# Causal attention on one core: where the value products stand between the fills of the second score pass

### What does this kernel compute?

```python
def _L1_attn_ref(x, Wk, Wq, Wv, Wo, bo, kln_g, kln_b, qln_g, qln_b):
    # HEADS = 16, HEADSIZE = 8
    k = jnp.einsum('bte,fe->btf', x, Wk).reshape(B, T, HEADS, HEADSIZE)
    q = jnp.einsum('bte,fe->btf', x, Wq).reshape(B, T, HEADS, HEADSIZE)
    v = jnp.einsum('bte,fe->btf', x, Wv).reshape(B, T, HEADS, HEADSIZE)
    k = _layernorm(k, kln_g, kln_b) * E ** (-0.25)
    q = _layernorm(q, qln_g, qln_b) * E ** (-0.25)
    dot = jnp.einsum('bihd,bjhd->bhij', q, k)
    dot = jnp.where(causal, -jnp.inf, dot)
    att = jax.nn.softmax(dot, axis=-1)
    out = jnp.einsum('bhij,bjhd->bihd', att, v).reshape(B, T, E)
    return jnp.einsum('bte,fe->btf', out, Wo) + bo
```

### What was edited?

Steps 11 to 23 are the steps with both passes full that come after the opening's side work (`NG` = 3, `LAG` = 4, `STEPS` = 24). In these, TensorE does the first of the two fills of the second pass, then the value products, then the second fill. In all other steps the order stays. The other engines' programs are the same.

```diff
+        FULL_STEPS = range(2 * NG + LAG + 1, STEPS)
...
-                    second_pass(fills_b(s))
+                    between = 1 if s in FULL_STEPS else 2
+                    second_pass(fills_b(s)[:between])
                     if s in V_AT:
                         values(*V_AT[s])
+                    second_pass(fills_b(s)[between:])
```

### What does the profiler show before the change?

One profiled execution on the slowest core, in us unless ns is written; L12 is line 12 of the kernel. 1 busy time (PEld: TensorE's weight loads), 2 busy tenths in 40 slices (PEclk: granted clock), 3 DMA queues, 4 the chain that ended last, 5 costly groups with the idle time before them and its releaser, 6 DMA issues.

```text
span 1011.5 us, 19081 instructions
## 1 busy us (share of the span) xinstructions
PE 861.2 (85%) x6808; PEld 527.5 (52%) x6808; DVE 629.2 (62%) x1650; ACT 516.8 (51%) x1090; POOL 465.1 (46%) x497
## 2 busy tenths in 40 slices
PE   6876998899858888899988679987998588889998
PEld 3553776467635444444635447763676344444445
DVE  5988785678688665330269877846785886662202
ACT  3325786478645564542142257764776455655311
POOL 4767881388532322210167678813884324222101
PEclk9999999999987698799989989999999887998999
DMA  9101110011000000000000010100110000000000
GB/s 350 79 2 25 25 28 2 22 28 29 1 1 1 1 1 1 1 1 21 12 13 2 2 32 18 28 2 22 28 29 1 1 1 1 1 1 1 1 21 21
DMA packets 11630, 21.62 MB, mean 21 GB/s; under 512 B 1424, under 2 KB 6928, under 8 KB 11024
## 3 DMA queue, kind: packets, MB, share of 16 engines
q1 hardware_dynamic: 11248, 18.60, 6.3%
q10 hardware_dynamic: 288, 1.78, 0.5%
HBM read 11.87 MB, written 1.05 MB: 13 GB/s over the span
## 4 chain that ended last, share of the span: by engine, by line
PE 57%; DVE 20%; POOL 12%; issue 5%; ACT 4%; DMA 1%; POOLq 0%; SPq 0%; DVEq 0%; ACTq 0%
PE bank L844 11%; PE bank L392 10%; PE bank L755 4%; DVE arena L1245 4%; PE bank L652 3%; POOL arena L1789 3%; POOL arena L1799 3%; PE bank L834 3%; PE bank L604 3%; POOL arena L1804 2%; PE bank L511 2%; PE bank L741 2%; PE bank L722 2%; DVE arena L1087 2%; POOL arena L1758 2%
## 5 line engine op out<-in xcount | busy, mean ns | idle before, releaser
L392 PE MATMUL bank<-consts_sb,arena 128*128 128x128 f32 x1040 | 160.2, 295 | 76.8 <-DVE arena L1237 18.9
L392 PEld LDWEIGHTS bank<-consts_sb,arena 128*128 128x128 f32 x1040 | 123.7, 150 | 142.7 <-issue 64.1
L1395 ACT ACTIVATE arena<-bank 128x512 f32<-128x512 f32 (+2 forms) x300 | 143.6, 555 | 70.7 <-PE bank L392 27.8
L1706 POOL TENSOR_TENSOR rstd<-vareps,neghalf 128x1 f32<-128x1 f32 x96 | 53.0, 552 | 251.4 <-DVE vareps L903 251.4
L1245 DVE TENSOR_REDUCE arena<-bank 128x2 f32<-128x1024 f32 (+3 forms) x128 | 98.0, 818 | 43.5 <-PE bank L709 42.8
L1789 POOL TENSOR_TENSOR arena<-arena,neghalf 128x16 f32<-128x16 f32 x32 | 93.0, 2906 | 61.1 <-DVE arena L1089 61.0
L844 PE MATMUL bank<-arena,weights 128*128 128x512 f32 x256 | 111.9, 594 | 1.6 <-ACT arena L1674 1.6
L1856 POOL TENSOR_SCALAR_AFFINE_SELECT arena<-arena 128x256 f32<-128x256 f32 x128 | 51.2, 414 | 134.1 <-ACT arena L1614 131.6
L511 PE MATMUL bank<-weights,x_features 128*128 128x512 f32 x192 | 98.6, 627 | 13.5 <-DVE arena L1102 6.7
L1614 ACT ACTIVATE arena<-bank 128x1024 f32<-128x1024 f32 (+1 forms) x96 | 81.2, 880 | 23.2 <-PE bank L741 23.1
L1527 ACT ACTIVATE arena<-bank,arena 128x128 f32<-128x128 f32 x256 | 69.5, 383 | 36.2 <-DVE arena L1130 36.2
(11 more groups left out here) (178 smaller groups left out, 1623.2 us busy)
## 6 DMA issues: line engine op xcount, KB each, us to landing
arena<-arena SPq DMA_DIRECT2D x56, 130.0 KB, 2.3
weights<-wts_dram SPq DMA_DIRECT2D x1, 2824.0 KB, 19.4
weights<-wts_dram SPq DMA_DIRECT2D x1, 1817.0 KB, 13.4
weights<-wts_dram SPq DMA_DIRECT2D x1, 1561.0 KB, 9.5
arena<-x_dram SPq DMA_DIRECT2D x6, 256.0 KB, 3.2
consts_sb<-consts_dram ACTq DMA_DIRECT2D x1, 1226.5 KB, 6.7
out_dram<-x_inner SPq DMA_DIRECT2D x16, 64.0 KB, 1.5
consts_sb<-consts_dram SPq DMA_DIRECT2D x1, 768.0 KB, 4.7
```

The lines of the kernel that those rows point to most:

```text
L392: mm = pe.transpose(bank[:, i * P:(i + 1) * P], src, ident)
L1395: return act.activation(dst, src, ACT.Copy)
```

### How fast was the old version?

| what | us |
|---|---|
| median of three executions | 1014.27 (1001.8 to 1016.12) |
| profiled execution: time, span | 1013.27, 1011.5 |
| busy over the span: TensorE, VectorE, ScalarE, GpSimd | 861.2, 629.2, 516.8, 465.1 |
| value products (L755), 512 instructions | 53.4 |
| second pass (L741), 256 instructions | 46.2 |
| maxima (L1245), 128 instructions | 98.0 |
| second pass waiting for the maxima, 345 to 425 us (first pair) | 6.2 in 11 waits |
| granted clock, 345-365, 365-385, 385-405, 405-425 us | 0.84, 0.85, 0.98, 0.74 |
| granted clock, 850-870, 870-890, 890-910, 910-930 us | 1.00, 1.00, 0.95, 0.80 |

### What was predicted before the run?

The prediction took TensorE as the engine nearly always at work in the causal stage, with waits for VectorE's maxima. Winning 0.6 us per three steps, 5.2 us over 26 steps, took 1014.3 to 1009 us, range 999 to 1016.

### Faster or slower?

Faster: a run takes 1.3% less time than it did.

| | before | after |
|---|---|---|
| median of six executions each, us | 1013.63 (1001.8 to 1016.12) | 996.32 (994.22 to 1001.78) |
| ratio, with its 95% interval | | 0.9869 (0.9826 to 0.9911) |
| span of the profiled execution, us | 1011.5 | 995.6 |
| TensorE busy, us | 861.2 | 852.6 |
| mean granted clock of the profiled execution | 0.940 | 0.951 |

The kernel became faster by about 1.3%, between 0.9 and 1.7%. The two medians of the table alone have the ratio 0.983. The kernel before spreads widely from one execution to the next, and 31 more executions of it, run later beside the experiments, had the median 1009.95 us, against which 996.3 is 0.987.

What follows compares the result with a forecast made beforehand.

Steps and rivals of the forecast that it cites:

- The second fill of the second pass waits for the maxima of the step's first fill, and the values fit in that gap: Causal stage, TensorE: waiting for VectorE to free a bank pair costs 7.2 us in 14 waits, second pair; value products fill it.
- VectorE caps the longest gap: some 0.45 us of 0.82 can be won: Step at 878 us: maxima end at 881.18, next first pass already starts at 881.71, so 0.45 us is counted, not 0.82.
- The 0.36 us gap closes: First of the three steps' gaps before the second fill: counted as won in full, 0.36 us.
- In steps that open bank 7 the values wait 0.4 us for ScalarE's copy, a net loss of 0.2: Step at 882 us: moved values wait some 0.4 us for bank 7, about the 0.34 us to hide; counted as -0.2.
- Three steps win 0.6 us, 5.2 us in all: Causal stage: 0.36 + 0.45 - 0.2, about 0.6 us per three steps; over 26 steps in both pairs, 5.2 us.
- The clock, low in the first pair's stage and not in the second's, can shift the time by more than the change itself: Granted clock, low in parts of the first pair's causal stage: may shift the time by more than the change; no size given.

### Why was the prediction right in its direction and too small in its size?

**What was measured.** Putting the value products between the two fills made the kernel faster by 1.3% (0.9869, interval 0.9826 to 0.9911); the prediction had said 0.5%, 1009 us, with a range down to 999. It gave 0.95 to a change within 2%, which holds. The median of 996.3 us lies below the range; 0.9869 of 1014.27 us, 1001 us, lies inside it. Part of the distance to the median is the starting point: the prediction took its 0.5% off 1014.27 us, while 31 later executions of the kernel before had the median 1009.95.

**The main cause, in two parts.** In the causal stage of each pair 13 of the 24 steps, 11 to 23, were reordered. TensorE hardly stands idle any more before the second fill of the second score pass. That shortens the reordered steps by 3.8 us in each pair of sequences, 7.7 us in all: 3.4 us from step 11 to the maxima of step 23 (48.6 to 45.2 us, both at the full clock) and 0.4 us in step 23 (3.74 to 3.30). The rest of the 15.9 us between the profiled executions, some 8 us, goes with TensorE's clock: with the gaps closed it was granted the full 2.4 GHz in stretches where before it fell to 1.2 GHz (0.50 from 908 to 916 us). From the maxima of step 23 on, the mean clock rose from 0.82 and 0.81 to 0.93 and 1.00, and the two stretches became 3.1 and 3.8 us shorter, 0.4 us of each by step 23's own order; the reordered steps of the first pair won a further 2.1 us over those of the second, with the clock up from 0.93 to 1.00. These are single executions. Over all of them the medians 1009.95 and 996.3 us are 13.6 us apart, of which 7.8 remain at equal clock, so that an estimate of 6 us is left for the clock.

**That the idle gaps cost clock was shown by itself.** With the old order kept and only useless products put in the gaps of 0.82 and 0.34 us, the steps stayed 48.6 us long, but the clock in them was 1.00, the stretches behind them fell to 23.7 us, and the kernel took 1001.8 us against 1009.95 (0.9921, interval 0.9889 to 0.9954). Eight of its ten executions had a mean clock of 0.957, of 31 of the kernel before only three, and at equal clock it was no faster than that kernel. Work that computes nothing made the kernel faster, through the clock.

The Trainium skill, page "TensorE: Matmul & The Clock Gate", section "A second HAM failure mode: psum-queue depth-cycling", describes a kernel whose short idle times between groups of products, while it cycles through accumulator banks, made the clock swing between its two levels. By that rule closing the gaps should bring clock back, and the traces of the whole change agree: gaps of 0.36, 0.82 and 0.34 us in three steps, and a clock of 0.81 behind them that became 1.00. Closing the gaps in part did not do it: with the change in steps 18 to 23 alone the clock behind them was 0.82.

**Step by step.**

- *The second fill of the second pass waits for the maxima of the step's first fill, and the values fit in that gap*: right. Those waits fell from 7.2 us in 14 to 1.8 us in 5 in the second pair.
- *VectorE caps the longest gap: some 0.45 us of 0.82 can be won*: right as a mechanism. The next first pass now starts 0.15 us after the maxima it needs. The cap was tighter than counted: this kind of step went from 3.67 to 3.40 us, a gain of 0.27.
- *The 0.36 us gap closes*: right, and it gave 0.43 us (4.21 to 3.78).
- *In steps that open bank 7 the values wait 0.4 us for ScalarE's copy, a net loss of 0.2*: this was mis-sized. They waited 0.19 us, and the step won 0.22 us (3.62 to 3.40). With these steps alone put back to the old order they took 3.62 us again. The copy started at the moment the first fill did (871.81 against 871.85), just as before the change (882.31 against 882.37). The wait could have been estimated from these rows: the copy ended at 882.90, and the values, 0.43 us behind the first fill, would have come at 882.80, so about 0.1 us and not 0.4.
- *Three steps win 0.6 us, 5.2 us in all*: they won 0.92 of 11.50 us, and the 26 steps 7.7 us.
- *The clock, low in the first pair's stage and not in the second's, can shift the time by more than the change itself*: this was left out of the sum, at nothing, as if the change could not move it. It was the larger error: the clock rose with the change, worth some 6 us by the medians, and the useless products show that filling the gaps raises it. It was misread too. The clock was low behind step 23 in both pairs (0.82 and 0.81), and the table of the kernel before had 0.80 for 910 to 930 us.

**What stays open.** Which stretch of work decides about the clock was not settled. The change in steps 11 to 17 alone brought some 14 us of half clock into steps 19 and 20 and ended at 1.0033 (0.9988 to 1.0078), no gain at all. The change in steps 18 to 23 alone made those steps as tight as in the full change, and still the clock behind them stayed at 0.82 (0.9995, 0.9959 to 1.0031). So it isn't the steps just ahead of the fall by themselves. Two of three kinds of steps reordered, with the gaps of 0.34 us left, kept a third of the gain (0.9956, 0.9923 to 0.999), and the clock behind was 0.82. Useless products in two of three kinds, with the gaps of 0.36 us left, did raise the clock, to 0.93. So it isn't the number of kinds by itself either. Only these useless products and the whole change, which both run over all thirteen steps and both take in the gaps of 0.82 and 0.34 us, kept the clock up. Small shifts of the schedule may also count; no run held the busyness and shifted the schedule alone. In the profiled executions the clock also differed where nothing had been changed, and moved those parts by some 3.5 us each way; why is open.

### What carries over to other kernels?

Where the busiest engine is TensorE, read the granted clock of each stretch beside the waits. A short wait may cost its own length once and the lower clock behind it a second time, in work that the change does not touch. Put independent work behind the first of two bank users, not behind the second, and check what paces the step next: here 0.92 of the 1.52 us of gaps could be won, and most of the rest was lost to VectorE's maxima (0.27 of 0.82 us won in that kind of step). Do not judge half of such a change alone: with seven of the thirteen steps reordered, the steps' own gain was taken back by a half clock in the steps behind them. Compare kernels at equal mean clock as well as by their medians; here that parted 7.8 us of order from some 6 us of clock.

### What did the runs show of the hardware?

- Filling idle time of TensorE with products that nobody reads made a kernel 0.8% faster (1001.8 against 1009.95 us), through the clock: in the profiled executions it was 0.93 behind them instead of 0.82 and 0.81, and at equal mean clock the two kernels took the same time within 0.2 us.
- Within one unchanged kernel the mean granted clock ran from 0.925 to 0.957 over 31 executions, and the time with it, from 1023.1 to 1001.16 us: 6.8 us per 0.01. The kernel with the filled gaps was granted 0.957 in eight of ten, the kernel before in three of 31.
- Within one execution the pattern repeats: with the change in steps 11 to 17, steps 11 to 23 took 50.9 us with a clock of 0.87 in both pairs. It need not: with the whole change the clock behind step 23 was 0.93 in the first pair and 1.00 in the second.
